# Keys, queries and gate as products of fp32r parts, logits in two passes, and new orders in the attention stage

**Trace summary.** How to read it: one execution, slowest core, us unless ns; L and a number is a source line. 1 busy time by engine, 2 the same in 40 slices (tenths; PEclk the granted TensorE clock), 3 DMA queues, 4 the chain that set the end, 5 groups by cost and what they waited for, 6 DMA issues and landing times.

```text
span 694.1 us, 14017 instructions
## 1 busy us (share of the span) xinstructions
PE 633.3 (91%) x3268; PEld 494.4 (71%) x3268; DVE 546.5 (79%) x1885; ACT 479.4 (69%) x1175; POOL 415.8 (60%) x378
## 2 busy tenths in 40 slices
PE   3679999999999999988399999999999899999990
PEld 1456777777777777755288888888888677777760
DVE  4659998888898988896167787778776499999993
ACT  2878888888888888753266676667666466666661
POOL 3427887777777778888315666766766533333331
PEclk9989999999999999999699999999999999999996
DMA  6812212222226000000122322332210222222221
GB/s 183 343 47 93 66 65 74 73 72 76 72 73 226 10 7 9 9 6 4 43 74 90 97 78 90 106 97 80 83 46 27 87 77 91 91 91 91 91 92 45
DMA packets 29909, 55.16 MB, mean 79 GB/s; under 512 B 6380, under 2 KB 13564, under 8 KB 29868
## 3 DMA queue, kind: packets, MB, share of 16 engines
q1 hardware_dynamic: 23212, 44.13, 19.3%
q0 software_dynamic: 6656, 10.57, 4.4%
HBM read 26.17 MB, written 31.78 MB: 83 GB/s over the span
## 4 chain that ended last, share of the span: by engine, by line
PE 37%; DVE 4%; issue 4%; ACT 2%; POOL 2%; DVEq 1%; DMA 0%; POOLq 0%; ACTq 0%
PE bank L1946 8%; PE bank L1947 8%; PE bank L1948 8%; PE bank L2013 3%; PE bank L2015 3%; PE bank L2014 3%; DVE z L1861 2%; PE bank L1941 1%; PE bank L1981 1%; DVE hid L1832 1%; ACT t_squares L1655 1%; POOL routed_y L1396 1%; DVE z L1851 1%; ACT y_t L1629 1%; PE bank L2042 0%
## 5 line engine op out<-in xcount | busy, mean ns | idle before, releaser
L414 POOL DMA_INDIRECT slot_x<-a_wide,a_slot_now x128 | 130.4, 1019 | 37.5 <-issue 37.0
L1396 POOL DMA_INDIRECT routed_y<-y_rows,dest x80 | 90.6, 1132 | 22.5 <-issue 17.9
L1576 ACT ACTIVATE gated<-bank 128x512 f32<-128x512 f32 (+1 forms) x96 | 50.6, 528 | 60.0 <-PE bank L1948 58.2
L1760 DVE TENSOR_TENSOR hid<-gated,bank 128x512 f32<-128x512 f32 (+1 forms) x96 | 57.2, 596 | 40.4 <-PE bank L1948 30.6
L1946 PE MATMUL bank<-xf_hi,xf_lo 128*128 128x512 f32 (+1 forms) x192 | 71.2, 371 | 1.4 <-DVE xf_lo L1751 1.4
L1693 POOL TENSOR_TENSOR h_lo<-hid,h_hi 128x512 fp32r<-128x512 f32 (+1 forms) x32 | 32.6, 1019 | 66.4 <-ACT h_hi L1583 63.3
L1720 POOL TENSOR_TENSOR h_lo<-hid,h_hi 128x512 fp32r<-128x512 f32 x24 | 33.6, 1399 | 63.3 <-ACT h_hi L1629 63.2
L1947 PE MATMUL bank<-xf_lo,xf_hi 128*128 128x512 f32 (+1 forms) x192 | 68.9, 359 | 0.0
L1948 PE MATMUL bank<-xf_hi 128*128 128x512 f32 (+1 forms) x192 | 68.9, 359 | 0.0
L1636 ACT ACTIVATE gated<-bank 128x512 f32<-128x512 f32 x64 | 38.0, 594 | 38.0 <-PE bank L2015 37.8
L1111 PE MATMUL bank<-xf_hi,s_lo 128*128 (+1 forms) x128 | 58.2, 455 | 4.1 <-DVE a_wide L1000 2.8
(11 more groups left out here) (212 smaller groups left out, 1963.5 us busy)
## 6 DMA issues: line engine op xcount, KB each, us to landing
routed_y<-shared SPq DMA_DIRECT2D x16, 512.0 KB, 3.8
routed<-routed_y SPq DMA_DIRECT2D x16, 512.0 KB, 3.4
slot_x<-a_wide SPq DMA_DIRECT2D x10, 524.0 KB, 6.2
xg<-slot_x SPq DMA_DIRECT2D x16, 262.0 KB, 2.7
res<-x SPq DMA_DIRECT2D x16, 256.0 KB, 3.0
out<-fin SPq DMA_DIRECT2D x16, 256.0 KB, 2.0
slot_x<-a_wide,a_slot_now POOLq DMA_INDIRECT x128
raw<-rg SPq DMA_DIRECT2D x8, 256.0 KB
```

Of the source, the lines that this page charges most:

```text
L414: g.indirect_dma_start(out=slot_x, out_offset=bass.IndirectOffsetOnAxis(ap=slot_now[q][:, c:c + 1], axis=0), in_=row_of(xf[q], c % J), in_ ...
L1396: g.indirect_dma_start(out=routed_y, out_offset=bass.IndirectOffsetOnAxis(ap=dest[k][:, j:j + 1], axis=0), in_=y_rows[k % 2][:, j * H:(j + ...
L1760: v.tensor_tensor(hid[c % 2][:, 0:n], gated[c % 2][:, 0:n], up_ps[c % 2][:, 0:n], ALU.mult).then_inc(R["r_hid"], 1)
```

**Starting point.**

| what | value |
|---|---|
| median of three runs | 697.59 us (694.45 to 699.68) |
| the profiled execution's own time | 696.02 us |
| its span in the profile | 694.1 us |
| TensorE (PE) busy | 633.3 us, 91% |
| VectorE (DVE) busy | 546.5 us, 79% |
| ScalarE (ACT) busy | 479.4 us, 69% |
| GpSimd (POOL) busy | 415.8 us, 60% |
| granted TensorE clock, mean | 0.969 of full |

**Task.**

```python
x = x + layernorm(attn(layernorm(x)))      # x: (16, 512, 128) fp32
x = x + layernorm(ffn(layernorm(x)))
# attn: q, k, v = x @ w_qkv.T + b;  q = silu(q);  k = softmax(k over tokens)
#       16 heads of 8:  out = q @ (k.T @ v);  out = layernorm(out) * g + b
#       out = out * sigmoid((x @ w_g1.T + b_g1) @ w_g2.T + b_g2);  out @ w_out.T + b_out
# ffn:  logits = rms(x) @ router_w.T (8 experts), top 2, capacity, dispatch
#       routed: silu(xg @ rg) * (xg @ ru) @ rd, 4*128 hidden
#       shared: silu(x @ sg) * (x @ su) @ sd,   8*128 hidden
```

**Modification.** Keys, queries and gate become three fp32r products each. The turned input is kept as a rounded part, copied by ScalarE, and a remainder, made by a new VectorE subtraction. Their weights are split once, at the start. The logits' weights lie side by side as 16 columns (rounded parts and remainders): one pass of 16 columns over the rounded features and one of 8 over the remainders, in place of three of 8. The two halves are added after they have been turned into rows. The product that puts the output's bias into PSUM becomes a piece of its own, ahead of the wait for its neighbours' input. The orders of the pieces in the loop body of TensorE, VectorE, ScalarE and GpSimd are new, with some of their waits. A scratch tile moves into the buffer of the first expert's weights, so the load of these also waits for the last squares that write the scratch.

```diff
+                def turned_xn_low(b):
+                    ready(v, "xnT", b + 1)
...
+                    v.tensor_tensor(xn_lo[:, :], turn_ps[:, :], xn_hi[:, :].bitcast(F32),
+                                    ALU.subtract).then_inc(S["xn_lo"], 1)
...
+                def by_features(dst, w_hi, w_lo):
+                    mm(dst, w_lo, xn_hi[:, :], start=True, stop=False)
+                    mm(dst, w_hi, xn_lo[:, :], start=False, stop=False)
+                    return mm(dst, w_hi, xn_hi[:, :], start=False, stop=True)
...
-                    mm(kg_ps[:, :], wqkv[:, H:2 * H], xn_t[:, :], start=True, stop=True).then_inc(S["k_in"], 1)
+                    by_features(kg_ps[:, :], wqk_hi[:, H:2 * H], wqk_lo[:, H:2 * H]).then_inc(S["k_in"], 1)
...
-                    mm(q_ps[:, :], wqkv[:, 0:H], xn_t[:, :], start=True, stop=True).then_inc(S["q_in"], 1)
+                    by_features(q_ps[:, :], wqk_hi[:, 0:H], wqk_lo[:, 0:H]).then_inc(S["q_in"], 1)
...
-                    mm(kg_ps[:, :], wg[:, :], xn_t[:, :], start=True, stop=True).then_inc(S["g_in"], 1)
+                    by_features(kg_ps[:, :], wg_hi[:, :], wg_lo[:, :]).then_inc(S["g_in"], 1)
...
-                    mm(kg_ps[0:E, :], wr_lo[:, :], hi, start=True, stop=False)
-                    mm(kg_ps[0:E, :], wr_hi[:, :], lo, start=False, stop=False)
-                    mm(kg_ps[0:E, :], wr_hi[:, :], hi, start=False, stop=True).then_inc(S["lgt_ps"], 1)
+
+                    mm(kg_ps[0:2 * E, :], wr_parts[:, :], hi, start=True, stop=False, skip_group_check=True)
+                    mm(kg_ps[0:E, :], wr_parts[:, 0:E], lo, start=False, stop=True,
+                       skip_group_check=True).then_inc(S["lgt_ps"], 1)
...
-                    v.tensor_copy(lg[:, :], kg_ps[:, 0:J * E]).then_inc(S["lg"], 1)
+                    both = kg_ps[:, 0:2 * J * E].rearrange("p (j s e) -> p j s e", s=2, e=E)
+                    v.tensor_reduce(je(lg[:, :]), both.rearrange("p j s e -> p j e s"), AX.X,
+                                    ALU.add).then_inc(S["lg"], 1)
...
-                def projected(b):
-                    ready(pe, "u", b + 1)
+                def output_bias(b):
...
                     mm(oy_ps[:, :], pick[:, :], bo_parts[:, :].rearrange("p (o h) -> p o h", o=1)
                        .broadcast_to([LO + 1, J, H]), start=True, stop=False, skip_group_check=True)
+
+                def projected(b):
+                    ready(pe, "u", b + 1)
...
-                sp.wait_ge(S["setup_dve"], 10)
+                sp.wait_ge(S["setup_dve"], 11)
+                sp.wait_ge(S["ssq_o"], B)
+                sp.wait_ge(S["ssq_y"], B)
                 for dst, src in expert_loads(0):
```

More of the change, by code:

```diff
@@ L116, in sb1 @@
                 return c1.enter_context(nc.sbuf_tensor("a_" + name, shape, dt))
-            wqkv = sb1("wqkv", [P, 3 * H])
+            wv = sb1("wv", [P, H])
+            wqk_hi, wqk_lo = (sb1(f"wqk_{x}", [P, 2 * H], F32R) for x in ("hi", "lo"))
             wo, wo_half = raw[:, 0:H], raw[:, H:2 * H]
@@ L126, in build @@
             pick_row = raw[0:LO + 1, 6 * H:7 * H]
-            assert 7 * H <= 3 * IR
+            wqk = raw[:, 7 * H:9 * H]
+            assert 9 * H <= 3 * IR and 7 * H + H <= 3 * IR - N
             wo_sum = sb1("wo_sum", [P, 1])
             wo_c = sb1("wo_c", [P, H])
-            wg = sb1("wg", [P, H])
+            wg_hi, wg_lo = (sb1(f"wg_{x}", [P, H], F32R) for x in ("hi", "lo"))
             bqkv = sb1("bqkv", [P, 3])
@@ L158, in build @@
             xn = sb1("xn", [P, N])
-            xn_t = sb1("xn_t", [P, N])
+            xn_hi, xn_lo = (sb1(f"xn_{x}", [P, N], F32R) for x in ("hi", "lo"))
             q_t = sb1("q_t", [P, N])
@@ L225, in build @@
             turn_ps, kg_ps, q_ps, oy_ps, small_ps, gate_ps, up_ps, sy_ps = bank
-            names = ("consts ident weights zeros_ready filled setup_dve setup_act wg_psum wg_copied bg_ready wo_sums bo_centred bo_hi "
-                     "sd_sums sd_centred s_hi_done s_lo_done "
-                     "stats1 mv1 ve1 ve2 rs12 ve_o rs_o xn nmr xnT_ps xnT q_in k_in g_in kmax kbias exp silu_q tanh_g "
+            names = ("consts ident weights zeros_ready filled setup_dve setup_act wg_psum wg_copied bg_ready wo_sums bo_hi "
+                     "sd_done s_hi_done s_lo_done "
+                     "stats1 mv1 ve1 ve2 rs12 ve_o rs_o xn nmr xnT_ps xnT xn_lo q_in k_in g_in kmax kbias exp silu_q tanh_g "
                      "ekT_ps ek aT_ps aT kv_ps kvn kvh rksum kvm out_ps ssq_o on onT_ps oa u y_ps ssq_y "
@@ L425, in step @@
                     live, live_x, first, last_of, chunk = turns(h, i, q)
+                    if live(0):
+                        power_out(i)
+                    if live(3):
+                        scatter(i - 3, (q - 3) % 2, (7,))
                     if live(1):
@@ L430, in step @@
                     if live(2):
-                        scatter(i - 2, (q - 2) % 2, (0, 1, 2, 3))
+                        scatter(i - 2, (q - 2) % 2, (0, 1))
                     if first(0):
                         low_shared(1)
+                    if live(2):
+                        scatter(i - 2, (q - 2) % 2, (2,))
+                    if first(-1):
+                        low_shared(0)
                     if live(0):
@@ L436, in step @@
                     if live(2):
-                        scatter(i - 2, (q - 2) % 2, (4, 5))
-                    if first(1):
+                        scatter(i - 2, (q - 2) % 2, (3, 4, 5))
+                        low(*chunk(2, 3))
+                    if first(0):
                         low_shared(2)
@@ L531, in normalise_x @@
                 def normalise_x(b):
+                    ready(act, "aT_ps", b)
                     ready(act, "nmr", b + 1)
@@ L574, in high_shared @@
                     else:
-                        act.wait_ge(S["sd_centred"], 1)
+                        act.wait_ge(S["sd_done"], 2)
                     copy(s_hi[:, k * IS:(k + 1) * IS], s_raw[:, k * IS:(k + 1) * IS]).then_inc(S["s_hi_done"], 1)
                 def round_weights():
-                    act.wait_ge(S["weights"], 12 * 16)
-                    copy(wr_hi[:, :], wr[:, :]).then_inc(S["setup_act"], 1)
+                    act.wait_ge(S["weights"], 13 * 16)
+                    copy(wqk_hi[:, :], wqk).then_inc(S["setup_act"], 1)
+                    act.wait_ge(S["wg_psum"], 1)
+                    copy(wg_hi[:, :], small_ps[:, 0:H]).then_inc(S["setup_act"], 1)
+                    copy(wr_parts[:, 0:E], wr[:, :]).then_inc(S["setup_act"], 1)
                     nc.scalar.mul(wo_half, wo, 0.5).then_inc(S["setup_act"], 1)
@@ L590, in step @@
                     live, live_x, first, last_of, chunk = turns(h, i, q)
[L591 to L596, removed]
+                    if first(0):
+                        high_shared(0)
                     if live(3):
@@ L604, in step @@
                         normalise_x(i + 1)
-                    if live(2):
-                        silu(*chunk(2, 0))
                     if first(0):
-                        high_shared(0)
+                        high_shared(1)
+                    if first(1):
+                        high_shared(2)
                     if live(2):
@@ L612, in step @@
                         high(*chunk(3, 3))
-                    if first(1):
-                        high_shared(2)
+                        weight_tanh(i - 3)
                     if live(-1):
@@ L618, in step @@
                         round_weights()
+                    if live(4):
+                        if last_of(4):
+                            shared_in(h + (q - 4) // 2)
+                    if live(2):
+                        silu(*chunk(2, 0))
                     if live(0):
@@ L631, in step @@
                     if live(3):
-                        weight_tanh(i - 3)
+                        if last_of(3):
+                            shared_out(h + (q - 3) // 2)
                     if live(0):
                         affine_out(i)
-                    if first(0):
-                        high_shared(1)
+                    if live(-1):
+                        silu_of_q(i + 1)
                     if live(2):
[L638 to L641, removed]
+                        high(*chunk(2, 1))
                     if live(-1):
@@ L644, in step @@
                     if live(2):
-                        high(*chunk(2, 1))
+                        silu(*chunk(2, 2))
+                    if live(0):
+                        squares_of_y(i)
+                    if live(1):
+                        features_high(i - 1)
                 steps(act.Fori, step)
@@ L692, in gate_weights_in @@
                 def gate_weights_in():
-                    v.wait_ge(S["wg_psum"], 1)
-                    v.tensor_copy(wg[:, :], small_ps[:, 0:H]).then_inc(S["wg_copied"], 1)
+                    v.wait_ge(S["setup_act"], 1)
+                    v.tensor_tensor(wqk_lo[:, :], wqk, wqk_hi[:, :].bitcast(F32),
```

(142 more changed lines are left out.)

104 lines of the change are left out of this document (30 added, 74 removed).

**Estimate beforehand.** The prediction took TensorE, without gaps in the attention loop, as the bound. From 697.6 us it took 11 for smaller products, added 3.5 for VectorE waits and 1 for the start: about 691, taken as 690, range 682 to 699.

**Effect.** The edit saved 1.6% of the run time.

The changed kernel takes 686.02 us, the median of 6 runs (685.74 to 688.31), beside 698.53 us for the kernel before (693.56 to 702.06). The ratio is 0.9843, with a 95% interval of 0.9807 to 0.9878: 1.6% faster, about 12.5 us. The forecast was 690 us.

A forecast was written before the change was run, and what follows sets the result against it.

The forecast's parts named there:

- TensorE sets the pace, and products can be priced from start to start: Attention loop: TensorE busy 20 of 20 us, 18.2 us a batch; smaller products and logits save 0.7 us a batch.
- 16 batches give 11 us: Attention loop: 0.7 us saved in each of 16 batches shortens the path by 11 us.
- VectorE's added subtraction gives back three or four us: Loop: 0.68 us more a batch makes VectorE some 98% busy; short TensorE waits on it cost three or four us.
- The strongest way to a slower kernel, VectorE as the pace: Loop: VectorE sets an 18.6 us batch, kernel about 704 us; chance of slower by over 1% 0.10.
- The start grows by about one us: Before the first keys: ScalarE and VectorE must split the weights, adding about one us.
- Some gain from the new orders, taken as one us: Reordered pieces: some gain called possible, so the sum of about 691 us was taken as 690.

**Why the prediction was right, and where its sum was wrong.**

The main cause, outright: the change gains 12.5 us (698.53 to 686.02) in two parts of about equal size. One is smaller work on TensorE where TensorE sets the pace; with the new orders kept and the old products put back, the kernel took 692.29 us, so the products and the logits are worth 6.3 us. A full step of the loop fell from 18.03 to 17.34 us. The other is the new orders, 7.2 us with the old products (699.51 to 692.29; the medians of the kernel before differ by a microsecond or two between sets of runs, so the parts do not add up exactly). Hardly any of these 7.2 us is in the loop: the step was 17.95 us with the new orders. The nearest cause that a run shows is TensorE's clock in the first 60 us, worth 5.2 us in the kernel before; that the orders win by it is argued, not shown. The prediction of 690 us and its direction held, but one of its terms, the orders, was badly undersized.

- **TensorE sets the pace, and products can be priced from start to start.** Right. It was busy for 199.7 of the 200 us from 60 to 260 us before, and for all of them after. A product in parts takes 0.70 us in place of 0.86, the logits 0.46 in place of 0.69. The prediction said 0.7 us a batch; a full step fell by 0.69 us, from 18.03 to 17.34. (Its 18.2 us was a single step; they last 17.8 and 18.25 by turns.) With the logits alone put back to three passes a step took 17.55 us. The Trainium skill, "FP8 and Floating Point Precision", section "TensorE Precision Notes", says that true fp32 goes through the array in four passes; the trace agrees, with 0.86 us against 0.23 for one pass of parts, a ratio of 3.7. Three such passes take 0.70 us, and so are the cheaper product.
- **16 batches give 11 us.** Too much. From the first ranks, at 59 us, to the thirteenth the profiles differ by 7.3 us, and by 1.0 us more up to the experts. Before that the products cost time: with the new orders and the old products the first ranks came at 56.5 us, with the new ones at 59.0. The products and logits together were worth 6.3 us in the new orders.
- **VectorE's added subtraction gives back three or four us.** Mis-sized. It is 0.67 us a batch, and VectorE is 94% busy, not the 98% foreseen. With the subtraction cut to 8 columns the step moved only from 17.33 to 17.29 us, and the kernel from 686.02 to 684.41 us, 1.6 us, with overlapping runs. What goes with its being so cheap is the place of its reader: with the same products in the old orders, the keys stood right behind the attention product and came 0.2 to 0.3 us late in each step, the step took 17.53 us, and the kernel 696.3 us. The strongest way to a slower kernel, VectorE as the pace, did not come about.
- **The start grows by about one us.** Right for the first keys: they wait 0.90 us for their weights' remainder and start at 13.61 us, not 12.65. In the old orders they waited 2.80 us for the remainder of the inputs. By the first ranks the new products cost 2.5 us.
- **Some gain from the new orders, taken as one us.** This is the step that failed. The prediction looked for their worth in waits of the full loop, saw none, and gave them a guess. They were worth 7.2 us with the old products, nearly all of it outside the full loop, and the prediction had no term for the clock of the first steps. There the kernel before has a granted clock of 0.89 from 20 to 35 us and 0.86 from 35 to 60 us, that is, stretches at 1.2 GHz between stretches at 2.4 GHz, behind waits of 1.2 to 2.1 us each; four output products took 2.08 us there against 1.16. With idle turnings put into these waits, and nothing else changed, the granted clock stayed full there and the kernel before took 692.43 us in place of 697.66, the same as with the new orders alone (692.29). So the clock is worth 5 us in the kernel before. How much of the orders' gain it is stays open: with the new orders alone the granted clock was still 0.86 from 35 to 60 us in the profile, and at an equal mean clock over the whole run the two kernels stood within 1 us of each other in some runs (692.8 against 691.9 to 692.4 at 0.973) and 2 to 4 us apart in others (694.0 to 695.9 against 692.1 and 692.2 at 0.969 to 0.971). The orders with idle turnings in their waits were not tried, which would tell. The Trainium skill, "TensorE: Matmul & The Clock Gate", Part 1, describes this gate: two levels, and which one is granted depends on how busy TensorE has just been. The trace agrees on the two levels (granted clock 1.00 and 0.50).

The sum for the products came out by luck: 11 us less 4.5 given back is 6.5, beside the 6.3 measured, because the gain and what is lost again were both put too high. What was short is the orders, about 1 us where 7.2 came; the gain was 7.6 us by the prediction and 12.5 in the runs.

The two parts also need each other. With all the new products in the old orders the kernel took 696.3 us, 3.2 us under the kernel before; in the new orders the same products bring 6.3 us. The clock does not make this difference, since idle turnings in the first waits left the products only 2.3 us (692.43 to 690.14) in the old orders. A longer wait of the first keys and the keys' place in the loop are the difference that the traces show.

Not shown: which of the reordered pieces brings the 7.2 us, and whether the changed kernel keeps the clock better than the kernel before. Its own profile speaks against that. Its passes of parts start 0.42 to 0.43 us apart until 28 us, where 0.23 is the distance at full clock:

```profile
14.18 0.63 PE L1147 MATMUL bank<-a_xn_lo,a_wqk_hi 128*128 128x512 f32 x1
14.60 0.63 PE L1148 MATMUL bank<-a_xn_hi,a_wqk_hi 128*128 128x512 f32 x1
...
28.18 0.40 PE L1146 MATMUL bank<-a_xn_hi,a_wqk_lo 128*128 128x512 f32 x1
28.42 0.39 PE L1147 MATMUL bank<-a_xn_lo,a_wqk_hi 128*128 128x512 f32 x1
```

The turning that starts at 18.64 us in both takes 0.60 us with the new orders and the old products, and 1.05 us in the changed kernel:

```profile
18.64 0.60 PE L1125 MATMUL bank<-ident,a_ek_t 128*128 128x128 f32 x4
18.64 1.05 PE L1137 MATMUL bank<-ident,a_ek_t 128*128 128x128 f32 x4
```

So the changed kernel too may have time to win in its first steps. Idle turnings in it were not tried.

**What to carry to other kernels.**

When one engine has no gaps, price a change on it by the distance between starts, count only the steps in which the pipeline is full, and measure the step there too. Look at the ramp apart: where TensorE works in short pieces with waits between, compare the granted clock of its windows and the spread of whole runs, because a spread that follows the mean clock can be time to be had, here 5 us for some idle work. When an operation is added to a busy engine, look at the work between it and its reader: here VectorE was 94% busy either way, and its remainder held up the keys in each step only where they stood right behind the attention product.

**What the runs showed of the hardware.**

- Short waits are enough to lose the clock: in the kernel before no wait of TensorE between 20 and 50 us is longer than 2.1 us, and the granted clock fell twice.
- One kernel's time falls into groups by mean clock: the kernel with the new orders alone took 691.9 to 692.4 us in six runs (0.970 to 0.976) and 697.3 and 697.6 us in two (0.966 and 0.967). The 0.007 between 0.973 and 0.966 is, by our estimate, 690 x 0.007 x 2 = 9.7 us more at the lower level, and costs half of that where TensorE has work; the groups are 5 us apart.
- The granted clock of a window can read full while products run at half rate. In the kernel before the window from 12 to 15 us reads 1.00, yet the first fp32 keys take from 12.65 to 14.52, 1.87 us, against 0.86 in the loop. In the changed kernel it reads 1.00 from 9 to 30 us, while its passes start 0.42 us apart until 28 us. Read it together with the distance between starts:

```profile
12.65 2.08 PE L1173 MATMUL bank<-a_xn_t,a_wqkv 128*128 128x512 f32 x2
14.52 1.70 PE L1179 MATMUL bank<-a_xn_t,a_wqkv 128*128 128x512 f32 x2
```

- A pass of fp32r parts right behind an fp32 product holds TensorE for 0.32 us, one behind its like 0.23 us. Each such join costs 0.09 us, which blocks of like products save.
